# Output weights of a split-float attention: high parts by a casting DMA, low parts by an accumulating DMA onto a negated copy

**Profile.** How to read it: one execution, slowest core, us unless ns; L and a number is a source line. 1 busy time by engine, 2 the same in 40 slices (tenths; PEclk the granted TensorE clock), 3 DMA queues, 4 the chain that set the end, 5 groups by cost and what they waited for, 6 DMA issues and landing times.

```text
span 195.7 us, 3121 instructions; the slowest of 8 cores (191.5 to 195.7 us)
## 1 busy us (share of the span) xinstructions
PE 166.4 (85%) x1160; PEld 151.2 (77%) x1160; DVE 164.0 (84%) x226; ACT 106.3 (54%) x255; POOL 134.9 (69%) x101
## 2 busy tenths in 40 slices
PE   7369999997982997999839996996849999699984
PEld 8269999996852986898738975895748897577973
DVE  1575468979899899999999999999998769995764
ACT  2174977597850756642677549370573547554220
POOL 0643399999999699784488998972387253964070
PEclk9957999999798599999999999999966999969999
DMA  5899999999105032253041910040000500030003
GB/s 136 269 317 325 336 347 321 328 337 298 41 13 203 0 111 59 101 214 107 3 161 32 254 41 0 20 194 3 0 2 0 212 6 0 0 104 3 3 0 107
DMA packets 8030, 24.51 MB, mean 125 GB/s; under 512 B 1040, under 2 KB 1552, under 8 KB 7888
## 3 DMA queue, kind: packets, MB, share of 16 engines
q1 hardware_dynamic: 7632, 23.99, 37.4%
q0 software_dynamic: 96, 0.26, 0.5%
q10 hardware_dynamic: 288, 0.07, 0.2%
HBM read 23.79 MB, written 0.52 MB: 124 GB/s over the span
## 4 chain that ended last, share of the span: by engine, by line
DVE 44%; PE 28%; POOL 10%; issue 6%; ACT 6%; DMA 4%; SPq 0%; DVEq 0%; ACTq 0%
PE pO L427 6%; DVE qb L873 6%; DVE OL L832 6%; DVE qb L869 5%; POOL qT L1060 4%; DMA QR<-wq 4%; POOL qx L1055 3%; PE pS L383 3%; PE pQ L343 3%; DVE qT L781 3%; DVE qb L863 2%; DVE qb L877 2%; DVE qa L865 2%; DVE qb L867 2%; DVE nmx L801 2%
## 5 line engine op out<-in xcount | busy, mean ns | idle before, releaser
L1055 POOL TENSOR_TENSOR qx<-qx,SIN 128x512 f32<-128x512 f32 x16 | 23.8, 1489 | 25.3 <-ACT qx L610 25.3
L300 PE MATMUL pQ<-XH,QH 128*128 128x256 f32 x120 | 35.7, 297 | 0.0
L301 PE MATMUL pQ<-XL,QH 128*128 128x256 f32 x120 | 35.0, 292 | 0.0
L302 PE MATMUL pQ<-XH,QL 128*128 128x256 f32 x120 | 35.0, 291 | 0.0
L1060 POOL TENSOR_TENSOR qT<-qT,qx 128x256 f32<-128x256 f32 x32 | 32.8, 1045 | 1.3
L1034 POOL TENSOR_TENSOR QL<-QR,QH 128x1024 fp32r<-128x1024 f32 x11 | 28.8, 2614 | 1.8 <-ACT QH L578 1.8
L300 PEld LDWEIGHTS pQ<-XH,QH 128*128 128x128 f32 x120 | 24.0, 200 | 0.7 <-issue 0.2
L427 PE MATMUL pO<-OH,AH 128*128 128x512 f32 x56 | 24.3, 434 | 0.0
L301 PEld LDWEIGHTS pQ<-XL,QH 128*128 128x128 f32 x120 | 24.1, 201 | 0.2
L302 PEld LDWEIGHTS pQ<-XH,QL 128*128 128x128 f32 x120 | 24.1, 201 | 0.0
L623 ACT ACTIVATE pS<-pS,nmx 128x64 f32<-128x64 f32 x64 | 18.4, 291 | 9.9 <-DVE nmx L801 9.9
(11 more groups left out here) (160 smaller groups left out, 440.8 us busy)
## 6 DMA issues: line engine op xcount, KB each, us to landing
QR<-wq SPq DMA_DIRECT2D x16, 512.0 KB, 8.2
OR<-wo SPq DMA_DIRECT2D x16, 512.0 KB, 4.8
KR<-wk SPq DMA_DIRECT2D x8, 256.0 KB, 8.8
UR<-wv SPq DMA_DIRECT2D x4, 512.0 KB, 9.0
fk<-fkT SPq DMA_DIRECT2D x1, 1024.0 KB, 12.2
acc<-x SPq DMA_DIRECT2D x2, 256.0 KB, 3.9
CR<-ctxT SPq DMA_DIRECT2D x1, 512.0 KB, 8.2
bias<-fbias SPq DMA_DIRECT2D x1, 256.0 KB, 13.7
```

What stands on the lines that cost most here:

```text
L300: pe.matmul(dst, lh, rh, start=k == 0, stop=False)
L301: pe.matmul(dst, lh, rl, start=False, stop=False)
L302: made = pe.matmul(dst, ll, rh, start=False, stop=k == last)
L1055: pool.tensor_tensor(x3, x3, SIN[:, :].unsqueeze(1).broadcast_to([128, 2, TOKENS]), ALU.mult).then_inc(g_qs, 1)
```

**Timings so far.**

| | before |
|---|---|
| time, median of 3 runs (lowest to highest) | 197.42 us (197.2 to 197.85) |
| span of the profiled execution, slowest core (all cores) | 195.7 us (191.5 to 195.7) |
| PE, PEld busy | 166.4 us (85%), 151.2 us (77%) |
| DVE, POOL, ACT busy | 164.0 us (84%), 134.9 us (69%), 106.3 us (54%) |
| chain that ended last, by engine | DVE 44%, PE 28%, POOL 10%, issue 6%, ACT 6%, DMA 4% |
| DMA traffic | 24.51 MB, mean 125 GB/s |

**Computes.**

```python
def reference(x, ctx, pos, mask, Wq, Wk, Wv, Wo, ffn_kernel, ffn_bias):   # x, ctx: 32 x 64 x 512
    x = x + xattn(layernorm(x), ctx, ctx, pos, mask, Wq, Wk, Wv, Wo)
    return x + mxfp4_matmul(layernorm(x), *quantize_to_mxfp4(ffn_kernel, 32), 32) + ffn_bias
...
def xattn(query, key, value, pos, mask, Wq, Wk, Wv, Wo):  # 32 heads of 128, 8 heads of k and v
    q, k, v = heads(query @ Wq), heads(key @ Wk), heads(value @ Wv)
    q, k = rope(q, pos), rope(k, pos)                      # q * cos + rotate_half(q) * sin
    k, v = repeat(k, 4), repeat(v, 4)
    scores = where(mask == 0, -1e9, q @ k.T / sqrt(128))
    a = softmax(scores) @ v
    return merge_heads(a) @ Wo                             # Wo: 4096 x 512
```

**Modification.** SyncE's load of `OR` and the buffer itself go. GpSimd issues instead, for each piece, a DMA from `wo` straight into `OH` that rounds to float32r on the way, and after ScalarE has written `OL = -OH` a second DMA of the same piece that adds `wo` onto `OL`. ScalarE's rounding copy becomes that negation, with a wait on the last use of the ring slot; all 16 subtractions go, 12 from VectorE and 4 from GpSimd. GpSimd's 32 issues stand at new places among its rotations and low parts. Declarations of semaphores are left out below.

```diff
@@ -48,8 +48,6 @@
 
 LOW_BY_VECTOR = (0, 1, 2, 3, 4)
 
-OUT_LOW_BY_POOL = (2, 13, 14, 15)
-
 VALUES_LOW_BY_VECTOR = (0, 1)
 FFN_TILES = EMB // 128
 
...
@@ -102,9 +100,9 @@
 
 
         with ExitStack() as loads:
-            CR, QR, KR, UR, OR = (loads.enter_context(nc.sbuf_tensor(name, shape, F32)) for name, shape in (
+            CR, QR, KR, UR = (loads.enter_context(nc.sbuf_tensor(name, shape, F32)) for name, shape in (
                 ("CR", [128, KC, TOKENS]), ("QR", [128, Q_RING, KC, 256]), ("KR", [128, K_RING, KC, 128]),
-                ("UR", [128, 2, KC, 256]), ("OR", [128, O_RING, 2, EMB])))
+                ("UR", [128, 2, KC, 256])))
         CL, QL = sb("CL", [128, KC, TOKENS], F32R), sb("QL", [128, Q_RING, KC, 256], F32R)
         KL, UL = sb("KL", [128, K_RING, KC, 128], F32R), sb("UL", [128, 2, KC, 256], F32R)
         OL = sb("OL", [128, O_RING, 2, EMB], F32R)
...
@@ -207,8 +206,7 @@
 
         def o_low_made(g):
 
-            by_pool = [j in OUT_LOW_BY_POOL for j in range(2 * g + 2)]
-            return [(s, by_pool.count(p)) for s, p in ((v_ol, False), (g_ol, True)) if p in by_pool[2 * g:]]
+            return [(d_ol[j % O_RING], 16 * (j // O_RING) + 16) for j in (2 * g, 2 * g + 1)]
 
         block = ctx.enter_context(nc.Block())
 
...
@@ -228,11 +226,6 @@
                 if p >= 2:
                     sp.wait_ge(e_v, p - 1)
                 sp.dma_start(UR[:, p % 2], wv[p]).then_inc(d_u[p % 2], 16)
-
-            def load_o(j):
-                if j >= O_RING:
-                    sp.wait_ge(e_o, 2 * ((j - O_RING) // 2) + 2)
-                sp.dma_start(OR[:, j % O_RING], wo[j]).then_inc(d_o[j % O_RING], 16)
 
             sp.dma_start(acc[:, 0], x[0]).then_inc(d_x[0], 16)
             sp.dma_start(acc[:, 1], x[1]).then_inc(d_x[1], 16)
...
@@ -250,34 +243,24 @@
             sp.dma_start(raw_mask[:, :], mask).then_inc(d_mask, 16)
             load_q(5)
             load_v(1)
-            load_o(0)
-            load_o(1)
             load_k(3)
             sp.dma_start(fk[:, :, :], fkT).then_inc(d_fk, 16)
             load_q(6)
-            load_o(2)
-            load_o(3)
             load_q(7)
             load_v(2)
             load_k(4)
             load_q(8)
-            load_o(4)
             sp.dma_start(bias[:, :], fbias).then_inc(d_bias, 16)
             load_k(5)
             load_q(9)
             load_q(10)
             load_v(3)
-            load_o(5)
-            load_o(6)
             for g in range(3, GROUPS):
                 for i in (2 * g + 5, 2 * g + 6):
                     if i < HALVES:
                         load_q(i)
                 if g + 3 < GROUPS:
                     load_k(g + 3)
-                for j in (2 * g + 1, 2 * g + 2):
-                    if j < HALVES:
-                        load_o(j)
             sp.wait_ge(v_y, 1)
             sp.dma_start(out[0], acc[:, 0]).then_inc(d_out[0], 16)
             for i, c in enumerate(COLUMNS):
...
@@ -586,10 +569,13 @@
                 act.wait_ge(d_u[p % 2], 16 * (p // 2) + 16)
                 act.copy(UH[:, p % 2], UR[:, p % 2]).then_inc(a_uh, 1)
 
-            def o_high(j):
+            def o_negated(j):
+
                 r = j % O_RING
                 act.wait_ge(d_o[r], 16 * (j // O_RING) + 16)
-                act.copy(OH[:, r], OR[:, r]).then_inc(a_oh, 1)
+                if j >= O_RING:
+                    act.wait_ge(e_o, 2 * ((j - O_RING) // 2) + 2)
+                act.mul(OL[:, r], OH[:, r].bitcast(F32), -1.0).then_inc(a_on, 1)
 
             def x_high(t):
                 act.wait_ge(e_xt, t + 1)
...
@@ -684,19 +670,19 @@
             exchange_q(4)
             exchange_k(2)
             k_high(3)
-            o_high(0)
+            o_negated(0)
             probs_high(0)
             exchange_q(5)
-            o_high(1)
+            o_negated(1)
             values_high(1)
             out_high(0)
             q_high(6)
             exponentials(1)
             exchange_k(3)
-            o_high(2)
+            o_negated(2)
             probs_high(1)
             q_high(7)
-            o_high(3)
+            o_negated(3)
             k_high(4)
             out_high(1)
             v_high(2)
...
@@ -706,8 +692,8 @@
                 q_high(2 * g + 3)
                 exchange_q(2 * g)
                 exponentials(m)
-                o_high(2 * m)
-                o_high(2 * m + 1)
+                o_negated(2 * m)
+                o_negated(2 * m + 1)
                 probs_high(m)
                 exchange_q(2 * g + 1)
                 exchange_k(g + 1)
...
@@ -722,17 +708,17 @@
                     w4_copy(w4_tile(g))
 
             g = GROUPS - 1
-            o_high(2 * g - 2)
+            o_negated(2 * g - 2)
             exchange_q(2 * g)
             exponentials(g - 1)
             exchange_q(2 * g + 1)
             probs_high(g - 1)
             w4_copy(w4_tile(g))
-            o_high(2 * g - 1)
+            o_negated(2 * g - 1)
             out_high(g - 1)
-            o_high(2 * g)
+            o_negated(2 * g)
             exponentials(g)
-            o_high(2 * g + 1)
+            o_negated(2 * g + 1)
             probs_high(g)
             out_high(g)
             w4_copy(w4_tile(g + 1))
...
@@ -825,11 +811,6 @@
                     dve.wait_ge(a_ah, values_made(g, t))
                     dve.tensor_tensor(AL[:, g % 2, heads], src.rearrange("p b (a q) -> p a b q", q=SEQ),
                                       AH[:, g % 2, heads].bitcast(F32), ALU.subtract).then_inc(v_al, 1)
-
-            def o_low(j):
-                r = j % O_RING
-                dve.wait_ge(a_oh, j + 1)
-                dve.tensor_tensor(OL[:, r], OR[:, r], OH[:, r].bitcast(F32), ALU.subtract).then_inc(v_ol, 1)
 
             def quantise(n):
 
...
@@ -962,8 +943,6 @@
             quantise_some(1, 4)
             query_cos(5)
             probs_low(0)
-            o_low(0)
-            o_low(1)
             values_low(1)
             quantise_some(4, 5)
             mask_and_maximum(1)
...
@@ -973,7 +952,6 @@
             probabilities(1)
             quantise_some(8, 11)
             probs_low(1)
-            o_low(3)
             out_low(1)
             quantise_some(11, QUANT_DONE[2])
             for g in range(3, GROUPS + 1):
...
@@ -993,13 +971,9 @@
                     add_earlier_attention(0)
                 if g < GROUPS - 1:
                     query_cos(2 * g + 1)
-                if 2 * m not in OUT_LOW_BY_POOL:
-                    o_low(2 * m)
                 probs_low(m)
                 if g + 1 < GROUPS:
                     key_cos(g + 1)
-                if 2 * m + 1 not in OUT_LOW_BY_POOL:
-                    o_low(2 * m + 1)
                 if g == GROUPS:
                     add_earlier_attention(1)
                 quantise_some(by_exp, late)
...
@@ -1043,10 +1017,18 @@
                 pool.tensor_tensor(UL[:, p % 2], UR[:, p % 2], UH[:, p % 2].bitcast(F32),
                                    ALU.subtract).then_inc(g_ul, 1)
 
-            def o_low(j):
+            def load_o_high(j):
+
                 r = j % O_RING
-                pool.wait_ge(a_oh, j + 1)
-                pool.tensor_tensor(OL[:, r], OR[:, r], OH[:, r].bitcast(F32), ALU.subtract).then_inc(g_ol, 1)
+                if j >= O_RING:
+                    pool.wait_ge(e_o, 2 * ((j - O_RING) // 2) + 2)
+                pool.dma_start(OH[:, r], wo[j]).then_inc(d_o[r], 16)
+
+            def add_o(j):
+
+                r = j % O_RING
+                pool.wait_ge(a_on, j + 1)
+                pool.dma_start(OL[:, r], wo[j], accum_op=ALU.add).then_inc(d_ol[r], 16)
 
             def turn_q(i):
                 g, j = i // 2, i % 2
...
@@ -1087,14 +1069,22 @@
             k_low(2)
             turn_q(2)
             turn_q(3)
+            load_o_high(0)
+            load_o_high(1)
             turn_k(1)
             k_low(3)
+            load_o_high(2)
+            load_o_high(3)
+            load_o_high(4)
             turn_q(4)
             turn_k(2)
             turn_q(5)
+            add_o(0)
+            add_o(1)
             q_low(6)
-            o_low(2)
             q_low(7)
+            add_o(2)
+            add_o(3)
             turn_k(3)
             v_low(2)
             k_low(4)
...
@@ -1102,6 +1092,8 @@
                 if 2 * g + 2 < HALVES:
                     q_low(2 * g + 2)
                 turn_q(2 * g)
+                load_o_high(2 * g - 1)
+                load_o_high(2 * g)
                 if 2 * g + 3 < HALVES:
                     q_low(2 * g + 3)
                 turn_q(2 * g + 1)
...
@@ -1111,9 +1103,11 @@
                     k_low(g + 2)
                 if v_pair(g + 1):
                     v_low(v_pair(g + 1))
-            o_low(13)
-            o_low(14)
-            o_low(15)
+                add_o(2 * g - 2)
+                add_o(2 * g - 1)
+            load_o_high(15)
+            add_o(14)
+            add_o(15)
             for t in range(TILES):
```

(7 more changed lines are left out.)

**Effect.** The edit cost 18.9% of the run time.

The changed kernel took 234.54 us (median of 4 runs, 234.03 to 234.87) against 197.38 us before; the ratio is 1.1887, 95% interval 1.1861 to 1.1913. That is 37.2 us, where 8 us were forecast and the range ended at 215.

A forecast was written before the change was run, and what follows sets the result against it. VectorE was taken to hold the kernel from 43 to 160 us. From 197.4 us, less 8 for its relief, plus 6 at the start, 8 in the steady groups and 2 at the tail: about 205.5 us, range 198 to 215.

The forecast's parts named there:

- VectorE's relief: VectorE, mid-kernel: 12 subtractions of 1.73 us go, 20.7 us in all, of which up to 8 us comes back.
- The start: First output-weight product: ScalarE stands for the casting load, first accumulate lands near 63 us against 51.05; +6 us after absorption.
- GpSimd's issues: GpSimd: 32 issues at 1.0 to 1.16 us, about 34 us, less four subtractions; busy from 135 to some 158 us.
- The steady groups: Accumulates stand behind GpSimd's low parts, operands ready at 119 to 121 us; +2 us net in each of four groups.
- The tail: End of the kernel: the last piece loads late and needs a second transfer, +2 us.
- the landing: Accumulating transfers, from issue until the operands are there: taken at 5 us, in the start and the steady groups.

**Why the prediction was wrong: right direction, the steady groups' waits sized at a third.**

The main cause of the 37 us is that each group's low part of the output weights came to wait for an accumulating DMA, and that TensorE, which works in a fixed order, stood for it: 42.9 us of waits in seven places, where the kernel before had none for these weights. With TensorE's wait alone taken away, and every DMA kept, the kernel took 215.75 us instead of 234.54; with the accumulating DMAs gone, 204.78; with SyncE's early loads and ScalarE's rounding put back and only the accumulates kept, 233.15.

Slower by 8 us, 205.5, was forecast, with a range to 215; it was 234.54. Point by point:

- **VectorE's relief, "up to 8 us".** The size held. VectorE's busy time fell by 23 us, and with neither the accumulates nor late casting loads in the way the kernel took 191.34 us, 6 us under the kernel before (ratio 0.9696). GpSimd was 10 us less busy in that run too, so not all of the 6 us need be VectorE's.
- **The start, +6 us.** It was 7.8 us: the maximum over the scores of the third group came at 79.1 us against 71.3. TensorE's first product with the output weights was to begin near 63 us instead of 51; it began at 63.55, but by luck. The first accumulate was to be issued near 58 us and to land in 5 us; it was issued at 53.3 us, and it and its neighbour took 8.5 us at the median to land.
- **GpSimd's issues, 34 us, and GpSimd at 158 us busy.** Over-sized: the gathers at 1.0 to 1.16 us were no measure. A casting issue took 0.57 us and an accumulating one 0.92 us at the median, 23.7 us in all, and GpSimd was 137.6 us busy.
- **The steady groups, +2 us in each of four.** This is the step that failed. The forecast had the operands ready at 119 to 121 us for a product that began at 112.2, 7 to 9 us late, and wrote this down as +2 us net without a reason from the trace. From the maximum of the third group to that of the last, five steps, the kernel before took 101.6 us (71.3 to 172.9) and the changed one 125.6 us (79.1 to 204.65): 24 us, not 8. It isn't even: one step, from the fifth group's maximum to the sixth's, went from 23.8 to 36.0 us, and the other four gave 5.2, 3.6, -0.5 and 3.5 us.
- **The tail, +2 us.** From that last maximum to the end it took 22.8 us before and 28.1 us after: +5.3 us. The last piece now needs a load (5.8 us), a negation and an accumulate (5.3 us) in a row.

The maxima of the third and the last group, before and then after:

```profile
71.31 0.69 DVE L801 TENSOR_REDUCE nmx<-pS 128x8 f32<-128x512 f32 x1
...
172.91 0.69 DVE L801 TENSOR_REDUCE nmx<-pS 128x8 f32<-128x512 f32 x1
...
79.10 0.69 DVE L787 TENSOR_REDUCE nmx<-pS 128x8 f32<-128x512 f32 x1
...
204.65 0.69 DVE L787 TENSOR_REDUCE nmx<-pS 128x8 f32<-128x512 f32 x1
```

The three terms as measured, 7.8 + 24.0 + 5.3 us, are 37 us; the relief, 8 us apart in the forecast, is already inside them. Three things made the steady term three times as large.

First, the landing was taken at 5 us, from plain loads that land in 4.8 us. The accumulating ones landed in 7.2 us at the median and up to 10.2 us. Two of them are in flight at once: the first two landed in 8.5 us at the median, the last one, with no other DMA of GpSimd beside it, in 5.3 us. And accumulating is slower than writing: with the same transfers written plainly instead of added, they landed in 4.7 us and the kernel took 217 us, 17 us less. DMA: Bandwidth & Descriptors of the Trainium skill, in Anatomy of one DMA, fits a DMA issued by GpSimd as 2.0 us and the bytes at 436 GB/s; for 512 KB that is an estimate of 3.2 us. The plain ones here took 3.6 to 6.5 us, the adding ones 5.3 to 10.2 us, so the measurement decides against that figure for an accumulate.

Second, only the first casting load was counted as a wait of ScalarE. In fact six such waits came to 38.4 us, because in each steady group the load is issued behind a rotation that itself depends on ScalarE, at most a few microseconds ahead of its negation, where SyncE used to run a group ahead. Together with the accumulate this closes a ring: rotation, casting load, negation, probabilities and exchange, rotation, accumulate, product, next projection. A wait in one group isn't absorbed in the next but sets its start. Both landings are inside the turn from 87 to 118 us (4.7 and 10.2 us). In the next turn the chain goes from the product through the projection and GpSimd's rotation straight to the next accumulate:

```profile
121.88 0.58 ACT qx L595
...
133.54 8.36 DMA OL<-wo
...
142.04 5.46 PE pO L410 x12
```

Behind this product the same chain runs through VectorE's quantising, from 153 to 165 us, which is the step that took 36.0 us. Issuing the same 32 DMAs earlier within each steady group brought 13.8 us back (220.73 us).

Third, the clock was left out. In the wait from 132 to 142 us TensorE did nothing, and its granted clock averaged 0.60 of full speed there, between its levels of 1.2 and 2.4 GHz. In the product that followed it was 0.50, the lower level; in the same product before it was 1.00. The rows give the stretch and its length, the busy time of PE, PEld, DVE, ACT and POOL, the granted clock, the DMA share and GB/s; the third is the kernel before:

```profile
132.00:142.00 10.00, 0.00 (x0) 0.00 (x0) 7.27 (x8) 4.15 (x19) 9.92 (x10) 0.60 0.69 128
...
142.00:147.00 5.00, 4.96 (x12) 3.97 (x13) 0.00 (x0) 1.06 (x1) 1.35 (x1) 0.50 0.75 213
...
112.20:116.00 3.80, 3.53 (x19) 2.73 (x18) 3.77 (x7) 0.88 (x2) 3.80 (x2) 1.00 0.23 84
```

The first matmul behind that wait took 0.77 us and those after it 0.63 us, where the first of this product took 0.40 us before. TensorE: Matmul & The Clock Gate of the Trainium skill, in The HAM clock gate, says that idleness halves this clock and sustained work releases it; the trace agrees, with 0.50 against 1.00 in these rows. Over the whole run the 168 matmuls of the products kept TensorE busy for 45.3 us before and 56.1 us after, 10.8 us more for the same work. With TensorE's wait alone taken away, it was 44.0 us. So the 18.8 us that this brought are the waits and the clock behind them together, which weren't measured apart.

The costs don't simply add. Without the accumulates, late casting loads cost 13.4 us (204.78 against 191.34); with accumulates at their place, taking the casting loads away and loading early changed almost nothing (233.15 against 234.54). TensorE's wait for the accumulate may have hidden them, but ScalarE also had 17 us more work in that run, so this isn't shown. And with accumulates that nobody waited for, their 8.4 MB and issues still cost 11.0 us, while the casting loads slowed from 4.8 to 6.6 us. How much of the 11.0 us was GpSimd's issue time stays open.

**What to carry to other kernels.**

A subtraction of 1.7 us on the busiest engine may be cheaper than a DMA that costs that engine nothing: ask when the operand is ready, not who is busy. Before moving work into a transfer, write down the ring from its issue through its landing to whatever lets the next issue happen, and count each landing in it at the length measured under load, with the clock that TensorE loses while it stands. A load that was prefetched must stay prefetched when another engine takes over its issue; put it ahead of that engine's waits, since the same 32 DMAs issued earlier in the group took 13.8 us less.

**What the runs showed of the hardware.**

- An accumulating DMA of 512 KB landed in 7.2 us at the median against 4.7 us for a plain casting one at the same place of the program, and the 16 of them kept the DMA engines busy for some 23 us more (79 against 56 us of all 16). Alone in GpSimd's queue but for the two small gathers, 16 accumulates took 51 us of all 16 engines and 16 casting loads 28 us.
- Its issue took GpSimd 0.92 us (median) against 0.57 us for a casting one.
- The first two accumulates, issued together, landed in 8.5 us at the median; the last one, with no other DMA of GpSimd beside it, in 5.3 us.
- With no accumulates about, a casting DMA from GpSimd landed in 4.8 us at the median (3.8 to 9.6), as SyncE's plain loads of these weights did before (4.8 us, 3.3 to 12.7). Issued as early as SyncE's, they took 5.6 us (4.0 to 20.6).
